# First step of a three-stage kernel: low halves of two weight matrices moved from VectorE to GpSimd

## The chip, the cores and the metric

One Trainium2 chip, of which the kernel uses one core. The metric is device time in microseconds (us) of one execution; lower is better. In what follows PE is TensorE (matrix products), DVE is VectorE, ACT is ScalarE, POOL is GpSimd and SP the engine that issues every DMA of this kernel.

## The reference

Four layers, each with a residual connection and a layer norm behind it: a Mamba-2 mixer, a ternary feed-forward layer, a gated linear recurrence, and a gated feed-forward layer with quantised weights. Only the first, the mixer, is touched here:

```python
zxbcdt = einsum('bld,di->bli', hidden_states, W_in)      # gate | xBC | dt
xBC = silu(conv4(xBC)); x, B, C = split(xBC)
dt = softplus(dt + dt_bias); dA = exp(dt * -exp(A_log))
h = h * dA + (dt * x) outer B;  y = h . C + D_skip * x   # scan over time
y = y * silu(gate)
y = y * rsqrt(mean(y * y) + EPS) * norm_w
out = einsum('bld,do->blo', y, W_out)                    # norm_w is folded into W_out's rows
```

The input has 2 sequences of 1024 tokens with 512 features; the mixer is 1024 wide inside, with 16 heads.

## The kernel before

`mamba2` runs the mixer in `NS = 8` steps of 256 tokens (`C = 2` chunks of 128 per step, the two sequences taken in turn). Every engine has a program of its own, written out by hand as a list of calls in a Python function (`sync`, `gpsimd`, `scalar`, `vector`, `tensor`); an engine runs its list strictly in order, and semaphores tie the lists together. So the order of the calls is the order of the work.

Matrix products keep nearly full precision by splitting each operand into a high half (rounded to the fast format) and a low half (the rest), and adding three products: high x high, high x low, low x high (`three`). The weights come from HBM in thirteen `pieces` through four staging buffers: 0 is the B/C/dt weight, 1 to 4 the x weight, 5 to 8 the gate weight (`NX = 5`, `NG = 9`), 9 to 12 the output weight (`NW = 13`). For each piece ACT makes the high half (`high_piece`) and DVE the low half as staged minus high (`low_piece`, L586; for the output weights the norm weight is multiplied in on both sides, L397, L398 and L589). A buffer is loaded again when its low half is made. The four buffers share their memory with `ygh` and `ygl`, the halves of the mixer's result, so the first `high_y` waits until all thirteen low halves exist.

In a step the names that matter here are: `x_proj(s, p)` and `gate(s, p)`, projections on PE (p = 0 to 3, L814); `evict` (L450, L453), by which ACT empties the projection's PSUM banks into `xpre` and `xs`; `conv_pair` (L650), six taps on DVE per pair of blocks; `steps_in` (L613), the copy of dt that PE's `gram` (L834, L836) and ACT's `tokens` wait for; `gram` on ACT (L431, L433), which waits for PE's; `scan` (L675), `weigh` (L682), `mix` (L690), `cumulate` (L661, L666) on DVE; `turn(1)`, the next step's input, on ACT (L404) and DVE (L603); `own_heads` (L488) on ACT; `update` (L698), `output` (L706), `gating` (L713) and `low` (L719) on DVE; `high_y` (L441) on ACT; `out_proj` on PE (L814 with `woh`, `wol`). In the first step POOL has only `halos` to do, four tiny copies (L359 to L363).

Of the kernel before, what the change touches and what calls it, by code (L numbers as in the profile page):

```python
# [8 lines left out]
F32 = mybir.dt.float32  # L9
# [80 lines left out]
def mamba2(nc, signals, psum, ident, powers, x_in, x_turned, x_out, da_d, c_d, w_x, w_bc, w_gate, w_out, conv, head_terms, d_skip, norm_w, fill, space, following):  # L90
# [8 lines left out]
    B = 2  # L99
# [16 lines left out]
    def sem(name):  # L116
        return signals("a_" + name)
# [63 lines left out]

    s_small, s_const, s_prep = sem("small"), sem("const"), sem("prep")
    s_stage = [sem(f"stage{i}") for i in range(4)]
    s_whi, s_wlo = sem("whi"), sem("wlo")
    s_x, s_xr, s_st = ([sem(f"{n}{j}") for j in range(C)] for n in ("x", "xr", "st"))
    s_xh, s_xl = sem("xh"), sem("xl")
    s_bp, s_bcr, s_bacc, s_bconv, s_bhalo, s_cs = (sem(n) for n in ("bp", "bcr", "bacc", "bconv", "bhalo", "cs"))
# [45 lines left out]
    def sync(sp, following_stage):  # L233
# [76 lines left out]
    def gpsimd(pool, following_stage):  # L310
# [42 lines left out]
            order(pool.tensor_tensor(mv[:, j, 3:4], mv[:, j, 0:1], powers[:, 3:4], ALU.mult))  # L353
            pool.tensor_tensor(mv[:, j, 3:4], mv[:, j, 3:4], mv[:, j, 2:3], ALU.mult).then_inc(s_std, 1)

        def halos(s):
            b, other = s % B, (s + 1) % B
            pool.wait_ge(s_bconv, s + 1)
            order(pool.tensor_copy(bcarry[:, b, :], bcr[:, T:T + HALO]))  # L359
            pool.tensor_copy(bcr[:, 0:HALO], bcarry[:, other, :]).then_inc(s_bhalo, 1)  # L360
            pool.wait_ge(s_xc, M * (s + 1))
            order(pool.tensor_copy(carry[:, b], xpre[:, :, T:T + HALO]))
            pool.tensor_copy(xpre[:, :, 0:HALO], carry[:, other]).then_inc(s_halo, 1)  # L363

        for s in range(NS):
            if s:
                tree(C * s - 2)
                scale(C * s - 2)
                tree(C * s - 1)
                norm(C * s - 2)  # L370
            else:
                pool.wait_ge(s_small, 64)
            if s + 1 < NS:
                halos(s)
            if s:
                scale(C * s - 1)
                norm(C * s - 1)
# [10 lines left out]
    def scalar(act, following_stage):  # L388
        order = Order(act, s_act)

        def high_piece(i):
            _, hi, _, _, m = pieces[i]
            act.wait_ge(s_stage[i % 4], 16 * (i // 4 + 1))
            if m is None:
                act.activation(hi, staged(i), ACT.Copy).then_inc(s_whi, 1)
            else:
                act.activation(hi[:, 0, :], staged(i)[:, 0, :], ACT.Copy, scale=nrm[:, m:m + 1])  # L397
                act.activation(hi[:, 1, :], staged(i)[:, 1, :], ACT.Copy, scale=nrm[:, m + 1:m + 2]).then_inc(s_whi, 1)  # L398

        def turn(s):  # L400
            wait(act, s_gate, 4 * s)
# [176 lines left out]
    def vector(dve, following_stage):  # L578
# [1 line left out]
        scanned = {}  # L580

        def low_piece(i):
            _, hi, lo, _, m = pieces[i]
            dve.wait_ge(s_whi, i + 1)
            if m is None:
                dve.tensor_tensor(lo, staged(i), hi.bitcast(F32), ALU.subtract).then_inc(s_wlo, 1)  # L586
            else:
                for k in range(2):
                    ins = dve.scalar_tensor_tensor(out=lo[:, k, :], in0=staged(i)[:, k, :], scalar=nrm[:, m + k:m + k + 1],  # L589
                                                   in1=hi[:, k, :].bitcast(F32), op0=ALU.mult, op1=ALU.subtract)  # L590
                ins.then_inc(s_wlo, 1)
# [216 lines left out]
    def tensor(pe, following_stage):  # L808
# [130 lines left out]
        for s in range(NS):  # L939
# [35 lines left out]
            if s + 1 < NS:  # L975
# [1063 lines left out]
```

## Time and profile before

| | |
|---|---|
| median of 3 runs | 1096.08 us (1095.99 to 1096.73) |
| span of the profiled execution, first to last instruction | 1094.3 us |
| what lies around the span (median less span) | 1.8 us |
| PE busy | 1044.5 us, 95% of the span |
| DVE, ACT, POOL busy | 713.3, 575.2, 345.0 us |
| mean granted PE clock | 0.986 of full speed |

The span is what the trace can explain; a shift of its end is taken to be a shift of the run's time. PE's busy share says that whatever makes PE wait anywhere makes the kernel longer by as much, and that nothing else does.

### The profile page before, as it was taken

What the parts mean: (1) busy time and instruction counts of PE and PEld (TensorE: products, weight loads), DVE (VectorE), ACT (ScalarE), POOL (GpSimd) and SP (SyncE); (2) the same over time, 40 slices, a digit from 0 to 9 for tenths busy, and PEclk for the clock granted to TensorE, in tenths of its full rate; (3) what the DMA queues carried; (4) which work ended last, traced back from release to release, by engine and by line L of the source; (5) the groups of instructions that cost most, each with busy time, mean ns of one, the idle gap of its engine ahead of it and who ended that gap; (6) DMA issues with size and microseconds to landing.
All of it is one profiled execution on the core that took longest, in us unless ns stands there. A gap on an engine that the chain in (4) does not pass through costs nothing.

```text
span 1094.3 us, 17779 instructions
## 1 busy us (share of the span) xinstructions
PE 1044.5 (95%) x6784; PEld 915.4 (84%) x6784; DVE 713.3 (65%) x1217; ACT 575.2 (53%) x1189; POOL 345.0 (32%) x465
## 2 busy tenths in 40 slices
PE   5889999999999978999999999899999999999997
PEld 5869899998989966899999999788888888888886
DVE  5989999999998988576677688844341142233123
ACT  6867786876878664566656665563203312321320
POOL 2013324241442414443444354233213312321331
PEclk9989999999999989999999999999999999999999
DMA  7420322404122452401110111325011012001001
GB/s 248 163 91 24 131 64 88 141 11 150 50 104 82 147 197 65 163 1 40 40 39 2 39 40 33 133 96 211 1 50 66 1 39 77 0 13 65 1 1 58
DMA packets 44404, 81.18 MB, mean 74 GB/s; under 512 B 7200, under 2 KB 17312, under 8 KB 42272
## 3 DMA queue, kind: packets, MB, share of 16 engines
q1 hardware_dynamic: 44320, 80.05, 21.5%
q8 instruction: 54, 0.88, 0.3%
q14 instruction: 30, 0.25, 0.1%
HBM read 67.18 MB, written 12.85 MB: 73 GB/s over the span
## 4 chain that ended last, share of the span: by engine, by line
PE 75%; DVE 11%; ACT 7%; POOL 3%; issue 2%; DMA 2%; SPq 0%; POOLq 0%; DVEq 0%; ACTq 0%
PE banks L814 25%; PE banks L1866 21%; PE banks L1879 11%; PE banks L1514 7%; PE banks L1482 3%; PE banks L930 2%; DVE c_gx L1373 1%; PE banks L922 1%; DVE c_cv L1349 1%; PE banks L907 1%; PE banks L878 1%; ACT c_a L1248 1%; DVE c_mu L1364 1%; DVE c_gx L1370 1%; DVE c_xb L1328 1%
## 5 line engine op out<-in xcount | busy, mean ns | idle before, releaser
L1766 ACT ACTIVATE d_sg<-banks,d_gs 128x512 f32<-128x512 f32 x64 | 44.0, 688 | 224.9 <-PE banks L1866 224.9
L1809 DVE SCALAR_TENSOR_TENSOR d_h<-banks,d_us,d_sg 128x512 f32<-128x512 f32 x64 | 48.0, 750 | 163.7 <-PE banks L1866 151.4
L1740 POOL TENSOR_TENSOR d_hl<-d_h,d_hh 128x512 fp32r<-128x512 f32 x64 | 83.3, 1302 | 158.2 <-ACT d_hh L1770 158.1
L1879 PE MATMUL banks<-d_wd,d_hh 128*128 128x512 f32 x256 | 101.1, 395 | 0.0
L1879 PE MATMUL banks<-d_wd,d_hl 128*128 128x512 f32 x256 | 100.9, 394 | 0.0
L650 DVE SCALAR_TENSOR_TENSOR a_xs<-a_xpre,a_cvec,a_xs 128x256 f32<-128x256 f32 x192 | 92.2, 544 | 0.0
L814 PE MATMUL banks<-a_xth,a_wxh 128*128 128x256 f32 x256 | 75.4, 295 | 3.3 <-ACT a_xs L453 3.3
L675 DVE TENSOR_TENSOR_SCAN a_L<-a_L,a_ident 128x512 f32<-128x512 f32 x64 | 74.7, 1210 | 0.5
L814 PE MATMUL banks<-a_xth,a_wgh 128*128 128x256 f32 x256 | 73.9, 289 | 0.4 <-ACT a_sg L482 0.4
L340 POOL TENSOR_TENSOR a_sg<-a_sg 128x512 f32<-128x512 f32 x16 | 20.8, 1303 | 168.1 <-ACT a_sg L445 168.1
L814 PE MATMUL banks<-a_xtl,a_wxh 128*128 128x256 f32 x256 | 73.2, 286 | 0.0
L814 PE MATMUL banks<-a_xth,a_wxl 128*128 128x256 f32 x256 | 73.1, 286 | 0.0
L814 PE MATMUL banks<-a_xth,a_wgl 128*128 128x256 f32 x256 | 71.9, 281 | 0.0
L814 PE MATMUL banks<-a_xtl,a_wgh 128*128 128x256 f32 x256 | 71.8, 281 | 0.0
L814 PE MATMUL banks<-a_woh,a_ygh 128*128 128x512 f32 x128 | 55.1, 431 | 10.7 <-DVE a_ygl L719 10.7
L469 ACT ACTIVATE a_xdt<-banks,a_dt 128x64 f32<-128x64 f32 x256 | 56.7, 360 | 16.1 <-PE banks L878 16.1
L1879 PEld LDWEIGHTS banks<-d_wd,d_hl 128*128 128x128 f32 x256 | 48.1, 188 | 11.2
L1879 PEld LDWEIGHTS banks<-d_wd,d_hh 128*128 128x128 f32 x256 | 48.2, 188 | 11.0
L814 PEld LDWEIGHTS banks<-a_xth,a_wxh 128*128 128x128 f32 x256 | 49.8, 194 | 7.4 <-issue 3.9
L814 PE MATMUL banks<-a_wol,a_ygh 128*128 128x512 f32 x128 | 52.5, 410 | 0.0
L814 PE MATMUL banks<-a_woh,a_ygl 128*128 128x512 f32 x128 | 52.3, 408 | 0.0
L1866 PE MATMUL banks<-d_xtl,d_wg_late 128*128 128x512 f32 x128 | 51.5, 402 | 0.0
(272 smaller groups left out, 3114.3 us busy)
## 6 DMA issues: line engine op xcount, KB each, us to landing
a_L<-decays SPq DMA_DIRECT2D x16, 1024.0 KB, 4.7
a_xf<-in_x_turned SPq DMA_DIRECT2D x16, 256.0 KB, 3.7
a_xr<-in_x SPq DMA_DIRECT2D x16, 256.0 KB, 2.8
tokens<-a_xr SPq DMA_DIRECT2D x16, 256.0 KB, 2.1
c_xb<-tokens SPq DMA_DIRECT2D x16, 256.0 KB, 3.1
d_xin<-tokens SPq DMA_DIRECT2D x16, 256.0 KB, 5.0
d_r<-tokens SPq DMA_DIRECT2D x16, 256.0 KB, 2.7
d_wd_codes<-in_down_w SPq DMA_DIRECT2D x4, 1024.0 KB, 9.3
```

What stands on the lines that cost most here:

```text
L469: ins = act.activation(xdt[:, j, h * HD:(h + 1) * HD], ps_t[:, q % 2, 2 * j + i // 2, i % 2 * HD:(i % 2 + 1) * HD], ACT.Copy, scale=dt[:, ...
L650: ins = dve.scalar_tensor_tensor(out=out, in0=xpre[:, m, k:k + T], scalar=cvec[:, m, k:k + 1], in1=out, op0=ALU.mult, op1=ALU.add)
L675: scanned[j] = order.mark(dve.tensor_tensor_scan(own, own, ident4.rearrange("p h t -> p (h t)"), 0.0, ALU.mult, ALU.add))
L814: last = pe.matmul(out, lhs(i, k), rhs(c, k), start=(k, i, c) == (0, 0, 0), stop=(k, i) == (n - 1, 1))
L930: last = pe.matmul(ps_y[rows(i % 2), r, 2 * g + i // 2, :], xdt[:, j, h * HD:(h + 1) * HD], L[j][:, h, :], start=False, stop=True, skip_gr ...
L1482: done = pe.matmul(ps_x, x[:, k, cols(j)], wp[:, k, :], start=i == 0, stop=i == 3 * KD - 1)
L1514: done = pe.matmul(ps_x[:, q, m % 2, :], wp[:, k, m * P:(m + 1) * P], x[:, k, :], start=i == 0, stop=i == 3 * KD - 1)
L1740: pool.tensor_tensor(hl[:, m, :], h32[:, m % 2, :], hh[:, m, :].bitcast(F32), ALU.subtract).then_inc(s_hl, 1)
L1766: act.activation(sg[:, m % 2, :], ps_g[:, m % 2, :], ACT.Silu, scale=gs[:, m:m + 1]).then_inc(s_sg, 1)
L1809: dve.scalar_tensor_tensor(out=h32[:, m % 2, :], in0=ps_u[:, m % 2, :], scalar=us[:, m:m + 1], in1=sg[:, m % 2, :], op0=ALU.mult, op1=ALU. ...
L1866: ins = pe.matmul(out[:, m % 2, :], w(k, m), x[:, k, :], start=(k == 0 and x is xth), stop=(k == KD - 1 and x is xtl))
L1879: ins = pe.matmul(ps_o[:, c % 2, :], h[:, m, cols(c)], wd[:, m, :], start=(m == 0 and h is hh), stop=(m == M - 1 and h is hl))
```

## The change

All of it lies in the first step (s = 0):

- The low halves of the gate pieces (5 to 8) are made on POOL instead of DVE, between the two parts of `halos`, which is split into `bc_halos` and `halos`.
- The output pieces (9 to 12) are first multiplied by the norm weight on POOL, in place in the staging buffer, two halves each (`scale_piece`); ACT then makes the high half with one plain copy, and POOL the low half with one subtraction.
- ACT's high halves of the output pieces move from the end of the step to right behind `own_heads(0)`.
- ACT's `evict(0, 1)` moves ahead of the high halves of pieces 5 and 6.
- `out_proj(0)` waits for six low halves in its first half and for eight in its second; `high_y(0)` still waits for all eight.

```diff
+        def scale_piece(i):
+            m = pieces[i][4]
+            pool.wait_ge(s_stage[i % 4], 16 * (i // 4 + 1))
+            for k in range(2):
+                own = staged(i)[:, k, :]
+                ins = pool.tensor_scalar(own, own, nrm[:, m + k:m + k + 1], 1.0, ALU.mult, ALU.mult)
+            ins.then_inc(s_scaled, 1)
+
+        def low_piece(i):
+            _, hi, lo, _, _ = pieces[i]
+            pool.wait_ge(s_whi, i + 1)
+            pool.tensor_tensor(lo, staged(i), hi.bitcast(F32), ALU.subtract).then_inc(s_plo, 1)
...
             if s + 1 < NS:
+                bc_halos(s)
+                if s == 0:
+                    for i in range(NX, NG):
+                        low_piece(i)
                 halos(s)
+            if s == 0:
+                for i in range(NG, NW):
+                    scale_piece(i)
+                for i in range(NG, NW):
+                    low_piece(i)
...
             if n == 0:
-                act.wait_ge(s_wlo, NW)
+                act.wait_ge(s_plo, NW - NX)
...
+        evict(0, 1)
         high_piece(NX)
         high_piece(NX + 1)
-        evict(0, 1)
         high_piece(NX + 2)
         high_piece(NX + 3)
...
             own_heads(C * s)
+            if s == 0:
+                for i in range(NG, NW):
+                    high_piece(i)
...
-            if s == 0:
-                for i in range(NG, NW):
-                    high_piece(i)
             high_y(C * s)
...
             if s:
                 low(C * s - 1)
-            else:
-                low_piece(NX)
-                low_piece(NX + 1)
             conv_pair(s, 1)
-            if s == 0:
-                low_piece(NX + 2)
-                low_piece(NX + 3)
-            else:
+            if s:
                 mean_sq(C * s - 2)
...
             output(C * s + 1, 1)
-            if s == 0:
-                for i in range(NG, NW):
-                    low_piece(i)
             low(C * s)
```

What stands on POOL in the first step now, between the memsets of the start and the `tree` of the second step (wgl and wol are low halves, wgh and woh high halves, stage the staging buffers):

```order
L370 TENSOR_TENSOR a_wgl<-a_stage_95,a_wgh 128x4x256 [waits a_whi]
L370 TENSOR_TENSOR a_wgl<-a_stage_96,a_wgh 128x4x256 [waits a_whi]
L370 TENSOR_TENSOR a_wgl<-a_stage_97,a_wgh 128x4x256 [waits a_whi]
L370 TENSOR_TENSOR a_wgl<-a_stage_94,a_wgh 128x4x256 [waits a_whi]
L381 COPY a_carry<-a_xpre 128x24 [waits a_xc]
L382 COPY a_xpre<-a_carry 128x8x3 [waits a_pool_order]
L364 TENSOR_SCALAR a_stage_95<-a_stage_95,a_nrm 128x512 [waits a_stage1]
```

The four rows of L370 with wgl stand between the two parts of `halos`, and the first of eight rows of `scale_piece` (L364) behind them. From the last of those eight to the second step's `tree` the list reads:

```order
L364 TENSOR_SCALAR a_stage_94<-a_stage_94,a_nrm 128x512 [waits a_stage0]
L364 TENSOR_SCALAR a_stage_94<-a_stage_94,a_nrm 128x512
L370 TENSOR_TENSOR a_wol<-a_stage_95,a_woh 128x1024 [waits a_whi]
L370 TENSOR_TENSOR a_wol<-a_stage_96,a_woh 128x1024 [waits a_whi]
L370 TENSOR_TENSOR a_wol<-a_stage_97,a_woh 128x1024 [waits a_whi]
L370 TENSOR_TENSOR a_wol<-a_stage_94,a_woh 128x1024 [waits a_whi]
L343 TENSOR_TENSOR a_sg<-a_sg 128x4x128 [waits a_sq]
L344 TENSOR_TENSOR a_sg<-a_sg 128x2x128 [waits a_pool_order]
```

Before, the row of L362 (the first copy of `halos`) followed directly on that of L360, and the `tree` on L363; all the rows with wgl, wol and TENSOR_SCALAR are new on POOL.

DVE before, from the taps of `conv_pair(0, 0)` to `steps_in(0)`:

```order
L650 SCALAR_TENSOR_TENSOR a_xs_81<-a_xpre,a_cvec,a_xs_81 128x256 [waits a_dve_order] x4
L586 TENSOR_TENSOR a_wgl<-a_stage_95,a_wgh 128x4x256 [waits a_whi]
L586 TENSOR_TENSOR a_wgl<-a_stage_96,a_wgh 128x4x256 [waits a_whi]
L650 SCALAR_TENSOR_TENSOR a_xs_81<-a_xpre,a_cvec,a_xs_81 128x256 [waits a_acc,a_pre]
L650 SCALAR_TENSOR_TENSOR a_xs_81<-a_xpre,a_cvec,a_xs_81 128x256 [waits a_acc]
L650 SCALAR_TENSOR_TENSOR a_xs_81<-a_xpre,a_cvec,a_xs_81 128x256 [waits a_dve_order] x4
L586 TENSOR_TENSOR a_wgl<-a_stage_97,a_wgh 128x4x256 [waits a_whi]
L586 TENSOR_TENSOR a_wgl<-a_stage_94,a_wgh 128x4x256 [waits a_whi]
L650 SCALAR_TENSOR_TENSOR a_xs_81<-a_xpre,a_cvec,a_xs_81 128x256 [waits a_acc,a_pre]
L650 SCALAR_TENSOR_TENSOR a_xs_81<-a_xpre,a_cvec,a_xs_81 128x256 [waits a_acc]
L650 SCALAR_TENSOR_TENSOR a_xs_81<-a_xpre,a_cvec,a_xs_81 128x256 [waits a_dve_order] x4
L613 COPY a_dt<-banks 128x32 [waits a_zt]
```

and now the same piece of its list:

```order
L671 SCALAR_TENSOR_TENSOR a_xs_81<-a_xpre,a_cvec,a_xs_81 128x256 [waits a_dve_order] x4
L671 SCALAR_TENSOR_TENSOR a_xs_81<-a_xpre,a_cvec,a_xs_81 128x256 [waits a_acc,a_pre]
L671 SCALAR_TENSOR_TENSOR a_xs_81<-a_xpre,a_cvec,a_xs_81 128x256 [waits a_acc]
L671 SCALAR_TENSOR_TENSOR a_xs_81<-a_xpre,a_cvec,a_xs_81 128x256 [waits a_dve_order] x4
L671 SCALAR_TENSOR_TENSOR a_xs_81<-a_xpre,a_cvec,a_xs_81 128x256 [waits a_acc,a_pre]
L671 SCALAR_TENSOR_TENSOR a_xs_81<-a_xpre,a_cvec,a_xs_81 128x256 [waits a_acc]
L671 SCALAR_TENSOR_TENSOR a_xs_81<-a_xpre,a_cvec,a_xs_81 128x256 [waits a_dve_order] x4
L634 COPY a_dt<-banks 128x32 [waits a_zt]
```

The four rows of L586 are gone, so that the taps of the second and third pair follow on those of the first, with `steps_in` (L613 before, L634 now) behind them as it was.

ACT before, from the last row of `decay(0)` (L421) on; L395 is a high piece, L450 and L453 are an `evict`:

```order
L421 ACTIVATE a_sending<-a_turning,a_terms 16x256 [waits a_prep]
L395 ACTIVATE a_wgh<-a_stage_95 128x4x256 [waits a_stage1]
L395 ACTIVATE a_wgh<-a_stage_96 128x4x256 [waits a_stage2]
L450 ACTIVATE a_xpre<-banks 128x2x256 [waits a_xp]
L453 ACTIVATE a_xs_81<-banks,a_cvec 128x256 x2
L395 ACTIVATE a_wgh<-a_stage_97 128x4x256 [waits a_stage3]
L395 ACTIVATE a_wgh<-a_stage_94 128x4x256 [waits a_stage0]
L450 ACTIVATE a_xpre<-banks 128x2x256 [waits a_xp]
```

and now (L448 is `decay(0)`, L477 and L480 are the `evict`, L425 is a high piece):

```order
L448 ACTIVATE a_sending<-a_turning,a_terms 16x256 [waits a_prep]
L477 ACTIVATE a_xpre<-banks 128x2x256 [waits a_xp]
L480 ACTIVATE a_xs_81<-banks,a_cvec 128x256 x2
L425 ACTIVATE a_wgh<-a_stage_95 128x4x256 [waits a_stage1]
L425 ACTIVATE a_wgh<-a_stage_96 128x4x256 [waits a_stage2]
L425 ACTIVATE a_wgh<-a_stage_97 128x4x256 [waits a_stage3]
L425 ACTIVATE a_wgh<-a_stage_94 128x4x256 [waits a_stage0]
L477 ACTIVATE a_xpre<-banks 128x2x256 [waits a_xp]
```

`evict(0, 1)` stood third behind two high pieces and stands first now, with the four high pieces of the gate weights in one run between it and `evict(0, 2)`. Further down ACT's list four rows of L425 with woh, each waiting for `s_scaled`, now stand between `own_heads(0)` and `bc(1)`; before, eight rows of half the size (L397, L398) stood ahead of `high_y(0)`.

## Rows read from the trace of the kernel before

**Rows 1.** The page, part 1: engine, busy us, share of the span, instructions.

```profile
PE 1044.5 (95%) x6784; PEld 915.4 (84%) x6784; DVE 713.3 (65%) x1217; ACT 575.2 (53%) x1189; POOL 345.0 (32%) x465
```

**Rows 2.** The chain that ended last, 63 to 80 us: start, us, what.

```profile
63.77 0.69 DVE a_xs L706
64.46 5.31 DVE a_wol L589 x8
...
69.79 1.06 ACT a_ygh L441
...
70.88 1.24 DVE a_ygl L719
...
72.16 7.92 PE banks L814 x24
```

**Rows 3.** Timeline of PE: start, us, instruction, [idle before <- releaser].

```profile
25.45 0.45 PE L814 MATMUL banks<-a_xth,a_wxh 128*128 128x256 f32 x1 [3.29 <-ACT a_xs L453]
...
33.67 0.29 PE L834 MATMUL banks<-ident,a_turning 16*128 16x16 f32 x2
...
50.05 1.97 PE L930 MATMUL banks<-a_L,a_xdt 128*64 128x128 f32 x32
...
72.16 0.80 PE L814 MATMUL banks<-a_woh,a_ygh 128*128 128x512 f32 x1 [5.40 <-DVE a_ygl L719]
...
77.14 0.39 PE L814 MATMUL banks<-a_woh,a_ygh 128*128 128x512 f32 x1
...
79.69 0.39 PE L814 MATMUL banks<-a_woh,a_ygl 128*128 128x512 f32 x1
```

**Rows 4.** Windows on PE: stretch, length, busy us by engine, granted clock, DMA.

```profile
42.10:47.95 5.85, 5.85 (x49) 5.72 (x49) 4.82 (x10) 5.64 (x18) 0.00 (x0) 1.00 0.78 286
69.94:76.76 6.82, 4.60 (x11) 3.64 (x12) 5.88 (x8) 5.62 (x8) 3.48 (x3) 0.50 0.05 14
```

**Rows 5.** Timeline of ACT, 20 to 52 us.

```profile
21.77 2.00 ACT L395 ACTIVATE a_wgh<-a_stage 128x1024 fp32r<-128x1024 f32 x2
...
34.54 0.20 ACT L431 ACTIVATE a_btok<-banks 128x32 f32<-128x32 f32 x1 [1.72 <-PE banks L836]
...
48.55 1.14 ACT L404 ACTIVATE a_xth<-a_xf 128x512 fp32r<-128x512 f32 x2
```

**Rows 6.** Timeline of DVE, 20 to 64 us.

```profile
27.51 2.35 DVE L586 TENSOR_TENSOR a_wgl<-a_stage,a_wgh 128x1024 fp32r<-128x1024 f32 x2
...
32.26 2.45 DVE L650 SCALAR_TENSOR_TENSOR a_xs<-a_xpre,a_cvec,a_xs 128x256 f32<-128x256 f32 x6
...
49.20 1.29 DVE L603 TENSOR_TENSOR a_xtl<-a_xf,a_xth 128x512 fp32r<-128x512 f32 x2 [2.18 <-ACT a_xth L404]
...
58.87 1.21 DVE L713 TENSOR_TENSOR a_xs<-a_xs,a_sg 128x1024 f32<-128x1024 f32 x1
61.87 0.88 DVE L698 SCALAR_TENSOR_TENSOR a_S<-a_S,a_et,a_tmp 128x256 f32<-128x256 f32 x2 [1.79 <-PE banks L922]
```

**Rows 7.** Groups of POOL by form: busy us, mean ns of one | idle before.

```profile
L1189 POOL TENSOR_TENSOR c_gx<-c_gx,c_cv 128x1024 f32<-128x1024 f32 x8 | 19.3, 2411 | 37.3 <-ACT c_gx L1239 37.3
...
L326 POOL CAST a_ident<-ident 128x128 bf16<-128x128 f32 x4 | 1.0, 296 | 0.1
```

**Rows 8.** POOL beside DVE, 118 to 123 us, and POOL at 18.50 us.

```profile
18.50 2.25 POOL L359 COPY a_bcarry<-a_bcr 64x3 f32<-64x3 f32 x1 [13.63 <-DVE a_turning L595]
...
118.99 1.28 POOL L340 TENSOR_TENSOR a_sg<-a_sg 128x512 f32<-128x512 f32 x1 [18.37 <-ACT a_sg L445]
...
119.24 2.12 DVE L719 TENSOR_TENSOR a_ygl<-a_xs,a_ygh 128x1024 fp32r<-128x1024 f32 x1
...
120.35 1.61 POOL L341 TENSOR_TENSOR a_sg<-a_sg 128x256 f32<-128x256 f32 x1
```

**Rows 9.** Output weights: when issued, and in the DMA view the time to landing.

```profile
37.86 1.96 SPq L241 DMA_DIRECT2D a_stage<-in_w_out  x4
...
a_stage<-in_w_out SPq DMA_DIRECT2D x4, 512.0 KB, 5.2
```

More of the change, by code:

```diff
@@ L183, in mamba2 @@
     s_stage = [sem(f"stage{i}") for i in range(4)]
-    s_whi, s_wlo = sem("whi"), sem("wlo")
+    s_whi, s_wlo, s_plo, s_scaled = sem("whi"), sem("wlo"), sem("plo"), sem("scaled")
     s_x, s_xr, s_st = ([sem(f"{n}{j}") for j in range(C)] for n in ("x", "xr", "st"))
@@ L239, in load_piece @@
         def load_piece(i):
-            wait(sp, s_wlo, min(i - 3, NW))
+            if i >= NG:
+                sp.wait_ge(s_plo, min(i, NW) - NX - 3 if i < NW else NW - NX)
+            else:
+                wait(sp, s_wlo, i - 3)
             sp.dma_start(staged(i), pieces[i][0]).then_inc(s_stage[i % 4], 16)
@@ L354, in norm, with bc_halos @@
             pool.tensor_tensor(mv[:, j, 3:4], mv[:, j, 3:4], mv[:, j, 2:3], ALU.mult).then_inc(s_std, 1)
-        def halos(s):
+        def scale_piece(i):
[9 more added lines that the diff above has]
+            pool.tensor_tensor(lo, staged(i), hi.bitcast(F32), ALU.subtract).then_inc(s_plo, 1)
+        def bc_halos(s):
             b, other = s % B, (s + 1) % B
@@ L360, in halos @@
             pool.tensor_copy(bcr[:, 0:HALO], bcarry[:, other, :]).then_inc(s_bhalo, 1)
+        def halos(s):
+            b, other = s % B, (s + 1) % B
             pool.wait_ge(s_xc, M * (s + 1))
@@ L392, in high_piece @@
             _, hi, _, _, m = pieces[i]
-            act.wait_ge(s_stage[i % 4], 16 * (i // 4 + 1))
             if m is None:
-                act.activation(hi, staged(i), ACT.Copy).then_inc(s_whi, 1)
+                act.wait_ge(s_stage[i % 4], 16 * (i // 4 + 1))
             else:
-                act.activation(hi[:, 0, :], staged(i)[:, 0, :], ACT.Copy, scale=nrm[:, m:m + 1])
-                act.activation(hi[:, 1, :], staged(i)[:, 1, :], ACT.Copy, scale=nrm[:, m + 1:m + 2]).then_inc(s_whi, 1)
+                act.wait_ge(s_scaled, i - NG + 1)
+            act.activation(hi, staged(i), ACT.Copy).then_inc(s_whi, 1)
         def turn(s):
@@ L582, in low_piece @@
         def low_piece(i):
-            _, hi, lo, _, m = pieces[i]
+            _, hi, lo, _, _ = pieces[i]
             dve.wait_ge(s_whi, i + 1)
-            if m is None:
-                dve.tensor_tensor(lo, staged(i), hi.bitcast(F32), ALU.subtract).then_inc(s_wlo, 1)
-            else:
[L588 to L591, printed above, removed]
+            dve.tensor_tensor(lo, staged(i), hi.bitcast(F32), ALU.subtract).then_inc(s_wlo, 1)
         def taps(dst, src, vec, done):
@@ L736, in vector @@
                 low(C * s - 1)
-            else:
-                low_piece(NX)
-                low_piece(NX + 1)
             conv_pair(s, 1)
-            if s == 0:
-                low_piece(NX + 2)
-                low_piece(NX + 3)
-            else:
+            if s:
                 mean_sq(C * s - 2)
@@ L847, in out_proj @@
                     pe.wait_ge(s_ya, R * (n + 1))
-                if n == 0:
-                    pe.wait_ge(s_wlo, NW)
+            if n == 0:
+                pe.wait_ge(s_plo, NG - NX + 2 * half + 2)
             last = three(ps_o[j], lambda i, k: y[i][:, k, :], lambda c, k: wo[c][:, k, :], 4 * half, 4 * half + 4, M)
@@ L882, in gate @@
             if s == 0:
-                pe.wait_ge(s_wlo, NX + 1 + p)
+                pe.wait_ge(s_plo, 1 + p)
             if p < 2:
@@ L992, in mamba2 @@
                       "st": [Again(s_st[j], 16 * NS) for j in range(C)], "r": [Again(s_xr[j], 16 * NS) for j in range(C)]}}
-    split = [(s_wlo, NW + 1 + i) for i in range(len(following))]
+    split = [(s_wlo, NX + 1 + i) for i in range(len(following))]
     return (sync, gpsimd, scalar, vector, tensor), last, split, (scan_at, scan_end, sb.end, at_xf, at_xs)
```

## The prediction

> **What bounds the kernel now.** I read the page's first part, then the chain of waits, then PE's timeline around the first step. PE is busy for 95% of the span [rows 1], and the chain runs over PE from 72.16 on [rows 2]. PE's timeline shows no further idle worth naming in the steps that follow, so a shift of `out_proj(0)` is carried to the end one to one. The time can come only from PE's idle before that: 3.29 us ahead of `x_proj(0, 3)`, which waits for ACT's `evict(0, 1)`, and 5.40 us ahead of `out_proj(0)`, from 66.76 to 72.16 [rows 3]. The chain says what the second is made of: DVE's second `output` ends at 64.46, its four output pieces take 5.31 us, `high_y(0)` 1.06, `low(0)` 1.24 [rows 2]. A further term lies behind that idle: there PE ran at the lower clock level (granted 0.50, which is 1.2 GHz), 4.60 us for 11 products, 0.42 each [rows 4]. Later products of the same shape, eleven from 77.14 to 79.69, stand 0.232 apart [rows 3], so the lower level cost 11 x 0.19 = 2.1 us.
>
> So the change takes out 5.31 us of DVE work that stands on the chain, and 4.7 us (two rows of 2.35) of gate pieces ahead of it [rows 2, 6]. The question is what the same work does on POOL.
>
> **Part 1: `evict(0, 1)` sooner.** Two high pieces, 2.00 us, go from ahead of it to behind it [rows 5]: `x_proj(0, 3)` starts at 23.4 instead of 25.45, its idle falls from 3.29 to about 1.3, and its clock should stay up. This earns nothing by itself. The four high pieces and `evict(0, 2)` end when they did, as ACT has no gap there, and PE has to wait for these (`gate(0, 0)`, then the turned x). PE's idle moves, its end doesn't.
>
> **Part 2: POOL beside DVE.** One POOL subtraction of 128x1024 takes 2.41 us [rows 7], twice DVE's. What counts more is what it does to DVE. The trace has the two engines side by side: POOL L340 runs from 118.99 to 120.27, and DVE's L719, issued at 119.24, takes 2.12 us instead of the 1.24 it takes alone [rows 2], that is, it ends 1.09 behind POOL's end; POOL's next, L341, ends 0.60 behind DVE's [rows 8]. Both have two operands in SBUF. They run one after the other, in turn, each for its whole length, less about 0.15 (1.24 - 1.09) at each change of hands. Against it stands one row: POOL's tiny copy at 18.50 took 2.25 us beside DVE's taps, as if DVE kept its turn over six instructions [rows 8]. I take alternation, as the rows at 119 are full-size operands like those of the change.
>
> The Trainium skill ("SBUF — State Buffer", Who interferes with whom) says that a VectorE instruction with two SBUF inputs contends with a GpSimd instruction that reads SBUF, that whoever issues first holds the shared pair for the whole instruction, and that issue order and not the op's shape decides. The rows at 119 agree; the row at 18.50 doesn't. By that rule the sum is the one below (+3.8); by the row at 18.50 it would be about zero.
>
> **Gate pieces.** `evict` takes 1.6 (23.77 to 25.4 before), so the first high piece ends at 21.8 + 1.6 + 1.0 = 24.4 [rows 3, 5]. POOL's four, with one tap of DVE (2.45 / 6 = 0.41, [rows 6]) let in after each, take 4 x (2.41 + 0.41 - 0.30) = 10.1 and end at about 34.4. The third pair's taps can't start before `evict(0, 2)`, at about 29 as before, so the first of POOL's pieces lie beside the second pair and beside idle of DVE. DVE has done the second pair and two taps of the third by then, and needs four more: `steps_in` at 36.0 instead of 32.3, and the last pair ends at 38.5 instead of 34.7 [rows 6], although DVE has 4.7 us less to do. Bounds: 2.3 if the pieces lie wholly in DVE's idle, 5 if nothing overlaps. PE's `gram(0)` waits for `steps_in`: 36.1 instead of 33.67 [rows 3]. ACT's `gram(0)` at 34.54 follows it, and ACT then runs nearly without a gap to `turn(1)` at 48.55 [rows 5]; +2.4 makes that 51.0, ended 52.1.
>
> **Scaling.** Eight one-input operations of 128x512, of a kind that the trace of before doesn't have. Above: 1.28 us, a two-input operation of that size [rows 8]. Below: two-input operations of 512 and 1024 (1.28, 2.41) give 0.15 fixed and 0.28 per 128 elements; the cast of 128, 0.296 [rows 7], then has 0.146 per 128 elements, so 0.73 for 512. I take 0.8, nearer to the row with one input. The Trainium skill ("GPSIMD Engine Reference", 3.1) has a one-input loop over 512 elements at 0.769 us at best, about the same. The output weights are issued from 37.86 on and land 5.2 us later [rows 9], so POOL scales from about 43 on, in turn with DVE's scans and `mix`. DVE's work up to `turn(1)` is 47.02 (49.20 less the 2.18 of idle) - 34.7 = 12.3 us [rows 6]: 38.5 + 12.3 = 50.8, and about half of the eight, 4 x 0.8 = 3.2 us, fall between its instructions rather than beside operations on PSUM or its wait: `turn(1)` on DVE at T = 54.0 instead of 49.2. Bounds: T = 52.1, ACT's `turn(1)`, if scaling is hidden; T = 58, if all eight at 0.9 or more stand in DVE's way.
>
> **Output pieces.** ACT's high pieces follow `own_heads(0)`, about 53 to 57, ahead of `bc(1)`; the eight old ones behind `evict(1, 1)` are gone. From T on POOL makes four low pieces, 4 x 2.41 = 9.64 us. DVE has 10.88 us of work from `turn(1)` to the end of `gating`, 49.20 to 60.08, without idle, nearly all with two SBUF operands [rows 6]; so all four fit in between its instructions: `gating` ends at T + 20.5 = 74.5, `mix` 1.2 before, at 73.3. DVE then still has an update (0.88), two `output` (0.69 each) and `low(0)` (1.24): 74.5 + 3.5 = 78.0 [rows 2, 6]. PE says the same: the products of the second chunk (L930) wait for `mix` and take 1.97 [rows 3], and `x_proj(1, 2)` behind them takes half of 5.85 [rows 4]: 73.3 + 2.0 + 2.9 = 78.2. `high_y(0)`, which waits for the low pieces, is at 74.6 and no longer last.
>
> **Sum.** `out_proj(0)` at 78.0 instead of 72.16: +5.9. It now comes right behind `x_proj(1, 2)`, so its 2.1 us at the lower clock are saved: **+3.8**. PE's idle moves ahead of the second chunk's products, where DVE's `weigh` and `mix` are late; if the clock falls there, some of the 2.1 comes back. The profiled execution's span, 1094.3, plus 1.8 around it, is the median, so **1096.1 + 3.8 = 1099.9**. With T = 52.1 it is +1.9; with T = 58, +7.8. Within 0.2%, 2.2 us, this kernel's times can't be told from no change.
>
> **Rivals.**
> 1. *Alternation holds but scaling is hidden or cheap* (T = 52 to 52.4): +1.9 to 2.2, 1098, just "same". For it: DVE waited 2.18 us before `turn(1)` [rows 6]. Against: that wait is filled already by the gate pieces. Chance 0.17.
> 2. *Dear*: scaling near 1.28, or two POOL operations in a row before DVE gets its turn, or the clock falls behind the new idle (+2.1): +6 to +8, 1102 to 1104. For it: the clock was down behind the idle of 5.40 [rows 4]. Chance 0.22.
> 3. *DVE keeps its turn, as at 18.50*: POOL's pieces get only DVE's gaps (before `evict(0, 2)`, the 2.18, the 1.79 [rows 6]). DVE is then 10 us lighter, but the low pieces finish late, in the wait before `low(0)` at the earliest: gain and loss cancel within 2 us, 1094 to 1098. Chance 0.13.
> 4. *The other side: POOL's operations don't hold DVE up.* Then DVE is relieved of 5.31 us on the chain, POOL's last low piece is done by about 62, and `out_proj(0)` stands right behind `x_proj(1, 2)` at 66.8: -5.4 and -2.1, together -7.5, 1088.6. It decides itself at one number: a tap beside a POOL subtraction of 0.41, not over 2 us. Against it: [rows 8]. Part of it, POOL's work falling mostly beside DVE's operations on PSUM, gives 1091 to 1094. Chance 0.12.
> 5. *The move of `evict(0, 1)` does nothing*: is in the sum at zero already.
>
> **Chances.** The sum as it stands (1098.3 to 1101.5) 0.36; its own range is that. The time predicted is 1099.9. The range for 8 in 10 leaves out most of rival 4 and the end of rival 2: 1093.5 to 1104.0. Faster by over 0.2% (below 1093.9): rival 4, 0.12. Within 0.2%: rivals 1 and 3, less what of rival 1 exceeds 1098.3: 0.28. Slower: the rest, 0.60.
>
> **What would show it.** `x_proj(0, 3)` at 23.4 with granted clock 1.00, and a wait of PE behind it; POOL's subtractions near 2.4 us and DVE taps between them of 2 us and more; `steps_in` near 36; TENSOR_SCALAR near 0.8; `turn(1)` on DVE at 52 to 58; `gating`'s end near 74; no idle, or little, ahead of `out_proj(0)`, at 78. It would be wrong if taps beside POOL's subtractions stay at 0.41 (rival 4), if these last much longer than 2.4 while DVE's stay short (rival 3), or if PE's idle behind 55 us brings the lower clock to `out_proj(0)` again (rival 2).

## The result, and the profile after

The changed kernel is a little slower: ratio 1.0029 to the kernel before, 95% interval 1.0017 to 1.0042, that is +3.2 us (+1.9 to +4.6) on 1095.9. Medians of 12 runs each are 1097.53 and 1095.91, which by themselves differ by only 1.6 us. The changed kernel's single executions lie far apart (1095.4 to 1103.6), so its one profiled execution (span 1095.0) carries less than the ratio does. The forecast was +3.8 and "slower".

Of the page after, the engines' busy times, the row that answers to [rows 1]: POOL has 36 us more, DVE 6.5 us more although work was taken from it.

```profile
PE 1047.5 (96%) x6784; PEld 917.4 (84%) x6784; DVE 719.8 (66%) x1205; ACT 574.5 (52%) x1185; POOL 380.8 (35%) x481
```

PE's timeline of the first step after (compare [rows 3]):

```profile
22.48 0.55 PE L826 MATMUL banks<-a_xth,a_wxh 128*128 128x256 f32 x1 [2.24 <-ACT a_xs L480]
...
35.57 0.27 PE L846 MATMUL banks<-ident,a_turning 16*128 16x16 f32 x2 [3.11 <-DVE a_dt L634]
...
69.33 3.11 PE L942 MATMUL banks<-a_L,a_xdt 128*64 128x128 f32 x32 [2.22 <-DVE a_L L711]
...
75.77 0.39 PE L826 MATMUL banks<-a_woh,a_ygh 128*128 128x512 f32 x1
...
81.78 0.38 PE L871 MATMUL banks<-a_ones,a_sg 128*128 128x1 f32 x2 [0.30 <-POOL a_sg L345]
```

`x_proj(0, 3)` starts 3 us sooner, as meant, and nothing comes of it: PE then stands 3.11 us before `gram(0)`, which waits for DVE's `steps_in`. `out_proj(0)` starts at 75.77 instead of 72.16 and has no idle before it; its products stand 0.232 us apart from the first on (76.00 follows 75.77), so the 2.1 us at the lower clock level are saved there. The last row is `sum_sq(0)` behind `out_proj(0)`; it waits 0.30 us for POOL's `tree` (the sum of squares that it finishes).

The granted clock in three stretches of the first step after (stretch, length, busy us by engine, clock, DMA):

```profile
22.15:25.56 3.41, 3.08 (x14) 3.11 (x15) 3.41 (x5) 3.41 (x5) 2.19 (x1) 0.51 0.28 80
36.00:42.00 6.00, 3.88 (x18) 3.19 (x18) 5.97 (x10) 5.22 (x22) 2.29 (x2) 0.50 0.41 96
42.00:48.00 6.00, 6.00 (x37) 6.00 (x37) 5.79 (x8) 5.54 (x22) 4.93 (x4) 0.66 0.96 364
```

The clock is the third number from the end. It was 0.51, 0.50 and 0.66: PE ran wholly or in part at the lower level ahead of `gram(0)`'s wait and again behind it, where before [rows 4] it had 1.00 from 42.10 to 47.95.

POOL after, from the gate pieces to the first row of its `tree`:

```profile
23.37 10.09 POOL L370 TENSOR_TENSOR a_wgl<-a_stage,a_wgh 128x1024 fp32r<-128x1024 f32 x4 [2.21 <-ACT a_wgh L425]
...
43.07 9.28 POOL L364 TENSOR_SCALAR a_stage<-a_stage,a_nrm 128x512 f32<-128x512 f32 x8 [2.87 <-DMA a_stage<-in_w_out]
56.06 10.78 POOL L370 TENSOR_TENSOR a_wol<-a_stage,a_woh 128x1024 fp32r<-128x1024 f32 x4 [3.72 <-ACT a_woh L425]
73.73 5.71 POOL L343 TENSOR_TENSOR a_sg<-a_sg 128x512 f32<-128x512 f32 x1 [6.89 <-ACT a_sg L472]
```

DVE after (compare [rows 6]):

```profile
21.98 13.33 DVE L671 SCALAR_TENSOR_TENSOR a_xs<-a_xpre,a_cvec,a_xs 128x256 f32<-128x256 f32 x12 [1.12 <-ACT a_xs L480]
35.24 0.18 DVE L634 COPY a_dt<-banks 128x32 f32<-128x32 f32 x1
...
45.35 3.14 DVE L682 TENSOR_TENSOR_SCAN a_ex<-a_ex,a_zero 128x128 f32<-128x128 f32 x4
...
50.28 3.13 DVE L696 TENSOR_TENSOR_SCAN a_L<-a_L,a_ident 128x512 f32<-128x512 f32 x2
53.52 1.29 DVE L624 TENSOR_TENSOR a_xtl<-a_xf,a_xth 128x512 fp32r<-128x512 f32 x2
...
57.17 2.38 DVE L703 TENSOR_TENSOR a_bw<-a_btok,a_L 128x256 f32<-128x256 f32 x1
59.47 5.13 DVE L719 SCALAR_TENSOR_TENSOR a_S<-a_S,a_et,a_tmp 128x256 f32<-128x256 f32 x2
64.53 1.28 DVE L727 TENSOR_TENSOR a_xs<-banks,a_xs 128x512 f32<-128x512 f32 x2
...
70.34 1.21 DVE L734 TENSOR_TENSOR a_xs<-a_xs,a_sg 128x1024 f32<-128x1024 f32 x1
```

Twelve taps take 13.33 us (with a wait of their own inside), POOL's four subtractions beside them 2.52 each. `turn(1)` is at 53.52 instead of 49.20. Beside the output pieces `weigh` (L703) takes 2.38 and the two updates (L719) 5.13; the same instructions without POOL beside them take 0.43 and 0.88, as the rows of a run below show. `output` on PSUM (L727) keeps its 1.28.

The chain that ended last, pieces of it (start, us, what):

```profile
41.09 5.12 PE banks L826 x24
...
46.65 5.69 PE banks L826 x48
...
52.86 0.57 ACT a_xth L431
```

It comes to `turn(1)` over PE's gates and ACT, not over DVE beside the scaling: 24 products in 5.12 us, 0.213 each, against 0.122 (5.85 for 48) in [rows 4]. The two are close: ACT's first half of `turn(1)` ends at 53.43 (52.86 + 0.57), DVE's scans ahead of its own `turn(1)` at 53.41 (50.28 + 3.13).

### The profile page after: what moved, and what is told of

Same layout as the page of the kernel before. It is cut to its first block, busy times and chain, and to the rows that moved or that the text cites. A ratio compares the mean times of both kernels' runs of the same rounds, so it can differ in the third digit from the quotient of the medians.

```text
span 1095.0 us, 17779 instructions
## 1 busy us (share of the span) xinstructions
PE 1047.5 (96%) x6784; PEld 917.4 (84%) x6784; DVE 719.8 (66%) x1205; ACT 574.5 (52%) x1185; POOL 380.8 (35%) x481
## 4 chain that ended last, share of the span: by engine, by line
PE 74%; DVE 10%; ACT 6%; POOL 3%; issue 3%; DMA 2%; SPq 1%; POOLq 0%; DVEq 0%; ACTq 0%
PE banks L826 23%; PE banks L1878 21%; PE banks L1891 11%; PE banks L1526 8%; PE banks L1494 4%; PE banks L942 2%; PE banks L890 1%; DVE c_gx L1385 1%; PE banks L934 1%; PE banks L919 1%; DVE a_xs L671 1%; DVE c_cv L1361 1%; DMA c_xb<-tokens 1%; ACT c_a L1260 1%; DVE c_xb L1340 1%
## 5 line engine op out<-in xcount | busy, mean ns | idle before, releaser
L671 DVE SCALAR_TENSOR_TENSOR a_xs<-a_xpre,a_cvec,a_xs 128x256 f32<-128x256 f32 x192 | 100.6, 590 | 1.1 <-ACT a_xs L480 1.1
L343 POOL TENSOR_TENSOR a_sg<-a_sg 128x512 f32<-128x512 f32 x16 | 25.2, 1573 | 138.4 <-ACT a_sg L472 138.4
```

Of the source, the lines that this page charges most:

```text
L343: order(pool.tensor_tensor(sq[:, 0:4], sq[:, 0:4], sq[:, 4:8], ALU.add))
L671: ins = dve.scalar_tensor_tensor(out=out, in0=xpre[:, m, k:k + T], scalar=cvec[:, m, k:k + 1], in1=out, op0=ALU.mult, op1=ALU.add)
```

## The experiments

**The theories.** A: a POOL operation that reads SBUF and a DVE operation with two SBUF operands exclude each other, so POOL's work is paid for on DVE. B, the rival: nothing is held up; POOL is only slower, its results come late, and others wait for them. Every ratio below is to the kernel before on the same chip, and every start or wait is read from one execution of the run. "As A has it" means that A's expectation was met.

**1. The evict alone.**

```diff
+        evict(0, 1)
         high_piece(NX)
         high_piece(NX + 1)
-        evict(0, 1)
```

> The kernel before with evict(0, 1) moved ahead of the high halves of pieces 5 and 6, nothing else. By both theories x_proj(0, 3) starts near 22.5 to 23.5 instead of 25.45 and nothing is gained: DVE's first gate piece now waits 0.5 us longer for its high half, and ACT has no gap. Expected 1096.3, within 1 us of the kernel before; out_proj(0) at 72 to 72.8.

Measured: 0.9996 (0.9984 to 1.0008), no change. `x_proj(0, 3)` started at 21.90, and the idle won came back as 1.92 us before `gate(0, 0)` and at later places. Part 1 of the prediction stands: the move earns nothing.

**2. The gate pieces alone on POOL** (with the evict; output pieces as before on ACT and DVE). On POOL the new calls are those of the change; what goes on DVE, against the kernel before (cut):

```diff
-            else:
-                low_piece(NX)
-                low_piece(NX + 1)
             conv_pair(s, 1)
-            if s == 0:
-                low_piece(NX + 2)
-                low_piece(NX + 3)
```

> Only the gate pieces on POOL (with evict(0, 1) first); the output pieces stay as before on ACT and DVE. Theory A (a POOL operation that reads SBUF holds off DVE's operations with two SBUF operands, in turn): DVE's twelve taps of the second and third pair take about 13 us as in the changed kernel instead of 9.7 with the four pieces among them, steps_in near 35, out_proj(0) near 74.7 with about 5 us of idle and the low clock behind it as before: +2.5, 1098.4. Theory B (nothing is held off; POOL is only slow, and its results come late): taps stay at 0.41, steps_in at about 30.5, out_proj(0) 1.5 us sooner: 1094.5.

Measured: 1.0034 (1.0021 to 1.0047), as A has it. DVE:

```profile
21.95 13.33 DVE L675 SCALAR_TENSOR_TENSOR a_xs<-a_xpre,a_cvec,a_xs 128x256 f32<-128x256 f32 x12 [1.96 <-ACT a_xs L478]
...
52.67 1.29 DVE L628 TENSOR_TENSOR a_xtl<-a_xf,a_xth 128x512 fp32r<-128x512 f32 x2 [2.60 <-ACT a_xth L429]
```

The taps are those of the changed kernel to a hundredth, and `turn(1)` is at 52.67, though there is no scaling here; DVE waited 2.60 us for ACT. So this part alone makes a loss as large as that of the whole change, and in its trace the loss goes over the late `gram(0)` (ACT's part at 36.37 instead of 34.54), PE at the lower clock (0.50 from 40 to 44 us), and ACT's `turn(1)` (52.01 instead of 48.55). How much of the lower clock the late `gram(0)` brings is not shown: run 3 has it there without one.

**3. The output pieces alone on POOL** (gate pieces and evict as before; POOL's `scale_piece` and `low_piece` for 9 to 12 as in the change).

> Only the output pieces on POOL (scaling and low halves), ACT's high halves early; gate pieces and evict(0, 1) as before. Theory A: turn(1) on DVE 1 to 2 us later, then about 7 us of POOL's subtractions stand between DVE's instructions, against 5.3 us that leave the chain and 1.8 of waiting that is filled: out_proj(0) near 73.7, right behind x_proj(1, 2) and at the full clock: net about -0.5, 1095.5. Theory B: DVE is 5.3 us lighter and POOL done by 65: out_proj(0) at 67 at the full clock, -7, 1089.

Measured: 1.0002 (0.9989 to 1.0014), as A has it; B's -7 us is far off. DVE:

```profile
50.94 1.29 DVE L621 TENSOR_TENSOR a_xtl<-a_xf,a_xth 128x512 fp32r<-128x512 f32 x2 [4.08 <-ACT a_xth L428]
...
54.59 2.38 DVE L700 TENSOR_TENSOR a_bw<-a_btok,a_L 128x256 f32<-128x256 f32 x1
56.89 5.13 DVE L716 SCALAR_TENSOR_TENSOR a_S<-a_S,a_et,a_tmp 128x256 f32<-128x256 f32 x2
```

The same 2.38 and 5.13. `turn(1)` was late here too, but not through the scaling: DVE waited 4.08 us for ACT, and ACT for PE, which was at the lower clock although `gram(0)` was not late (stretch, length, busy us by engine, clock, DMA):

```profile
36.00:40.00 4.00, 2.50 (x13) 2.44 (x13) 3.79 (x5) 4.00 (x18) 0.00 (x0) 0.56 0.14 33
40.00:44.00 4.00, 4.00 (x23) 4.00 (x23) 3.90 (x10) 3.71 (x13) 0.92 (x1) 0.59 0.98 304
```

`out_proj(0)` started at 73.20, without idle and at the full clock. What leaves the chain (5.31 us, and the clock behind the idle) on one side, POOL's subtractions between DVE's instructions and the late `turn(1)` on the other, about cancel.

**4. POOL as busy, but only writing.** Each subtraction becomes memsets (writes of a constant) on the same tile; the scaling stays. The low halves of the gate and output weights are zero, so the sums lack these products' values, not their time.

```diff
-            pool.tensor_tensor(lo, staged(i), hi.bitcast(F32), ALU.subtract).then_inc(s_plo, 1)
+            flat = lo.bitcast(F32)
+            order(pool.memset(flat, 0.0))
+            order(pool.memset(flat, 0.0))
+            pool.memset(flat[:, 0:lo.shape[1] // 2, :], 0.0).then_inc(s_plo, 1)
```

> The changed kernel with each of POOL's eight subtractions replaced by memsets on the same tile that last about as long (0.97 + 0.97 + 0.5 us): they write and don't read, and the low halves of these weights are zero. The scaling stays. Theory A: taps beside them take 0.41 again, steps_in near 31, gating done by about 62, out_proj(0) right behind x_proj(1, 2) at 66 to 68 with little idle: -5 to -7, 1089 to 1091. Theory B (POOL's length, not its reads): as the changed kernel, 1097 to 1099.

Measured: 0.9940 (0.9926 to 0.9954), -6.6 us, as A has it. POOL, the memsets for one piece, and DVE beside them:

```profile
23.63 0.95 POOL L371 MEMSET a_wgl<- 128x1024 f32 x1 [2.19 <-ACT a_wgh L428]
24.64 0.95 POOL L372 MEMSET a_wgl<- 128x1024 f32 x1
25.65 0.53 POOL L373 MEMSET a_wgl<- 128x512 f32 x1
```

```profile
22.28 2.46 DVE L674 SCALAR_TENSOR_TENSOR a_xs<-a_xpre,a_cvec,a_xs 128x256 f32<-128x256 f32 x6 [1.12 <-ACT a_xs L483]
27.46 2.46 DVE L674 SCALAR_TENSOR_TENSOR a_xs<-a_xpre,a_cvec,a_xs 128x256 f32<-128x256 f32 x6 [2.72 <-ACT a_xs L483]
...
53.56 0.43 DVE L706 TENSOR_TENSOR a_bw<-a_btok,a_L 128x256 f32<-128x256 f32 x1
53.90 0.88 DVE L722 SCALAR_TENSOR_TENSOR a_S<-a_S,a_et,a_tmp 128x256 f32<-128x256 f32 x2
```

2.5 us for a piece, as the subtractions took, and DVE's six taps take 2.46 again; `weigh` and the updates 0.43 and 0.88. `steps_in` came at 29.84, and `out_proj(0)` behind `x_proj(1, 2)`, on PE:

```profile
67.16 0.49 PE L829 MATMUL banks<-a_woh,a_ygh 128*128 128x512 f32 x1
```

This is the run that decides between A and B: the same length on POOL costs these instructions of DVE nothing if POOL doesn't read. The zeros did not make PE faster: the products of `out_proj(0)` stand 0.23 us apart here too.

**5. Little scaling**: the norm weight is applied to one column of each half instead of 512, so it is missing from the other columns of the output weights.

```diff
-                own = staged(i)[:, k, :]
+                own = staged(i)[:, k, 0:1]
```

> The changed kernel with POOL's eight scalings cut from 512 columns to one each (norm weight applied to the first column alone). In the changed kernel they took 9.28 us and held DVE's scans, copy and cumulate off by 3.4 us, up to turn(1) at 53.5. If DVE is what turn(1) waits for, it comes 2.5 to 3.4 us sooner and so does all behind it: -2.5 against the changed kernel, about +0.7 against the kernel before. If ACT's turn (52.86, behind PE's gates at the low clock) is as late as DVE, only 0.6 is gained: about +2.6.

Measured: 1.0013 (0.9998 to 1.0028), between the two expectations. DVE's `turn(1)`:

```profile
52.70 1.29 DVE L624 TENSOR_TENSOR a_xtl<-a_xf,a_xth 128x512 fp32r<-128x512 f32 x2 [2.70 <-ACT a_xth L431]
```

DVE was ready and waited 2.70 us for ACT. In the changed kernel, then, two things were late to `turn(1)` at the same time: DVE with the scaling and ACT behind PE's gates (both 53.4). Taking one away gains 0.8 us there. The ratio is better than that of the changed kernel by 1.8 us, but the two intervals overlap.

**6. `steps_in` sooner** in the changed kernel, to take away the late `gram(0)`.

```diff
+            if s == 0:
+                steps_in(0)
             conv_pair(s, 2)
-            if s == 0:
-                steps_in(0)
-            else:
+            if s:
```

> The changed kernel with steps_in(0) ahead of the third conv pair instead of behind it, so that POOL's subtractions don't hold it up. Expected in both cases: PE's idle of 3.11 us ahead of gram(0) falls below 1 us and the clock stays up behind it, ACT's turn(1) comes 2 us or more sooner. If DVE's own list sets turn(1) (theory A: 3.4 us of scaling and the late taps stand in it), the time stays at that of the changed kernel, +3 against the kernel before; if the late gram and the clock behind it set it, +1.

Measured: 1.0049 (1.0034 to 1.0064), +5.4 us, slower than both expectations. The wait before `gram(0)` did go, and ACT's `turn(1)` came at 48.48, 4.4 us sooner. But ACT's high halves came sooner with it, so POOL began its output pieces at 51.68, ahead of DVE's `turn(1)`. POOL, then DVE:

```profile
51.68 11.32 POOL L370 TENSOR_TENSOR a_wol<-a_stage,a_woh 128x1024 fp32r<-128x1024 f32 x4 [0.65 <-ACT a_woh L425]
```

```profile
50.54 4.81 DVE L696 TENSOR_TENSOR_SCAN a_L<-a_L,a_ident 128x512 f32<-128x512 f32 x2
55.28 5.51 DVE L624 TENSOR_TENSOR a_xtl<-a_xf,a_xth 128x512 fp32r<-128x512 f32 x2
```

`turn(1)`, which the next projection waits for, took 5.51 us instead of 1.29. What POOL's work costs depends on which DVE instructions it meets.

**7. The same aim without POOL.** DVE makes all low halves again, two of the output pieces in its 1.8 us of waiting behind `gating(0)`; `high_y(0)` waits only for the piece (12) whose staging buffer it overwrites. Of the diff to the kernel before the calls alone are shown, without the waits that go with the new order.

```diff
             own_heads(C * s)
+            if s == 0:
+                high_piece(NG + 3)
+                high_piece(NG + 1)
...
             gating(C * s)
+            if s == 0:
+                low_piece(NG + 3)
+                low_piece(NG + 1)
             update(C * s + 1)
...
-                for i in range(NG, NW):
-                    low_piece(i)
+                low_piece(NG)
             low(C * s)
+            if s == 0:
+                low_piece(NG + 2)
```

> The kernel before, nothing on POOL: two output pieces' high halves on ACT right behind own_heads(0), their low halves on DVE right behind gating(0), in the 1.8 us in which it waited; the other two as before, but one ahead of low(0) and one behind it, and high_y(0), whose tile shares its memory with one staging buffer alone, waiting for that one. Expected: out_proj(0) at 66.5 to 68 instead of 72.16 and right behind x_proj(1, 2), the clock up: -5 and -2, 1087 if the kernel before is at 1094. If conv_bc(1) on DVE is held up by ACT's two pieces ahead of bc(1), 1 us less is gained.

Measured: 1.0005 (0.9993 to 1.0017): nothing, where -7 us were expected. PE, POOL and DVE:

```profile
65.91 0.50 PE L823 MATMUL banks<-a_woh,a_ygh 128*128 128x512 f32 x1 [0.45 <-DVE a_ygl L724]
...
76.81 0.58 PE L868 MATMUL banks<-a_ones,a_sg 128*128 128x1 f32 x2 [5.12 <-POOL a_sg L342]
```

```profile
65.30 10.13 POOL L340 TENSOR_TENSOR a_sg<-a_sg 128x512 f32<-128x512 f32 x1 [30.58 <-ACT a_sg L445]
```

```profile
65.78 1.40 DVE L592 SCALAR_TENSOR_TENSOR a_wol<-a_stage,a_nrm,a_woh 128x512 fp32r<-128x512 f32 x2
67.11 0.17 DVE L616 COPY a_dt<-banks 128x32 f32<-128x32 f32 x1
67.21 1.20 DVE L716 TENSOR_TENSOR a_xs<-a_xs,a_sg 128x1024 f32<-128x1024 f32 x1
68.34 2.45 DVE L653 SCALAR_TENSOR_TENSOR a_xs<-a_xpre,a_cvec,a_xs 128x256 f32<-128x256 f32 x6
70.72 1.20 DVE L724 TENSOR_TENSOR a_ygl<-a_xs,a_ygh 128x1024 fp32r<-128x1024 f32 x1
71.85 2.44 DVE L653 SCALAR_TENSOR_TENSOR a_xs<-a_xpre,a_cvec,a_xs 128x256 f32<-128x256 f32 x6
77.43 0.16 DVE L621 TENSOR_SCALAR a_rs<-banks 128x1 f32<-128x1 f32 x1 [3.13 <-PE banks L868]
```

`out_proj(0)` came at 65.91, 6.2 us sooner, as expected, and the time was given back behind it. POOL's `tree`, 1.28 us alone [rows 8], was issued at 65.30, while DVE was at `low(0)`, and took 10.13 us: DVE's instructions followed each other without a gap to 74.29 (71.85 + 2.44), and POOL, done with it at 75.43, got its turn only when DVE waited. PE stood 5.12 us before `sum_sq(0)` and ran `x_proj(1, 3)` behind it at 0.54 of the full clock, 5.1 us instead of 2.9; DVE's wait was for that same sum. So the exclusion works both ways, and PE's wait had only moved.

**8. As 7, with a new order of the gate pieces too** (`evict(0, 1)` first, `steps_in` ahead of the last two pieces).

> As e8_out_gaps, and in the gate part evict(0, 1) first, evict(0, 2) ahead of the last two high pieces, and DVE's gate pieces behind the second pair and behind steps_in, so that steps_in comes at 29.5 instead of 32.2. Expected: ACT's gram 1.5 us sooner, turn(1) 1 to 1.7 us sooner, the time 1 to 1.5 us below e8_out_gaps.

Measured: 0.9996 (0.9984 to 1.0008), no gain over run 7, whose loss it shares; `turn(1)` on DVE was at 49.10, against 47.88 in run 7, so the gate part did not do what was expected either (PE waited 2.94 us for ACT's silu and had the lower clock behind it).

**9. As 7, PE's `sum_sq(0)` behind other work.**

```diff
-                sum_sq(C * s - 2)
+                if s > 1:
+                    sum_sq(C * s - 2)
...
                 out_proj(C * s - 1, 0)
+                if s == 1:
+                    sum_sq(C * s - 2)
```

> e8_out_gaps with PE's sum_sq(0) in the second step moved behind x_proj(1, 3), gram(1) and the first half of out_proj(1). In e8 POOL's tree came during an unbroken run of DVE operations and took 10.13 us instead of 1.3, and PE stood 5.12 us before sum_sq(0). If that wait is where the 8 us won at out_proj(0) went, PE has other work until the tree is done (76.8) and the gain is kept: -5 to -7, 1088 to 1090. If something else gives it back (DVE's wait for the same sum, ACT), it stays within 1.5 us of e8_out_gaps.

Measured: 0.9971 (0.9961 to 0.9981), -3.2 us: PE's wait is gone, but the tree still takes 10.14 us and DVE then waits 4.18 for the sum, so about half of the 6.2 us is kept, less than the -5 to -7 that were expected.

**10. As 7, DVE gives way**: one wait behind its last output piece.

```diff
             if s == 0:
                 low_piece(NG + 2)
+                dve.wait_ge(s_tree, 1)
```

> e8_out_gaps with DVE waiting for POOL's tree behind its last output piece, so that POOL gets its turn there. Theory A (POOL waits as long as DVE's operations follow each other without a gap): the tree ends about 2.5 us behind the last piece, near 69.7, sum_sq(0) follows out_proj(0) without a wait, DVE loses 2.5 us that it had as a wait of 3.1 later: -6 to -8, 1087 to 1089. If POOL's tree is slow for another reason, DVE is held up as well and the time is that of e8 or worse.

Measured: 0.9952 (0.9937 to 0.9966), -5.3 us (1089.86 against 1095.22): faster than both kernels. POOL, DVE, PE:

```profile
65.77 3.05 POOL L340 TENSOR_TENSOR a_sg<-a_sg 128x512 f32<-128x512 f32 x1 [30.58 <-ACT a_sg L445]
```

```profile
70.21 0.19 DVE L616 COPY a_dt<-banks 128x32 f32<-128x32 f32 x1 [2.55 <-POOL a_sg L342]
```

```profile
66.39 0.50 PE L824 MATMUL banks<-a_woh,a_ygh 128*128 128x512 f32 x1 [0.49 <-DVE a_ygl L724]
...
72.05 0.28 PE L869 MATMUL banks<-a_ones,a_sg 128*128 128x1 f32 x2
```

The gain is near to, but short of, the -6 to -8 that were expected. The tree's first step takes 3.05, DVE waits 2.55 and doesn't need the later wait of 3.13, and `sum_sq(0)` follows `out_proj(0)` at 72.05 instead of 76.81, with no wait.

## Why the prediction was right

**The mechanism holds.** POOL's reading operations hold up DVE's two-operand ones: shown by runs 2, 3 and, above all, 4. The Trainium skill ("SBUF — State Buffer", Who interferes with whom) says that a VectorE instruction with two SBUF inputs contends with GpSimd's reads, not with its writes. Run 4 agrees (taps of 0.41 beside memsets, of up to 2.6 beside subtractions). The same section of the Trainium skill says that issue order decides who blocks. The pieces at 23 to 33 us can be read so, POOL and DVE having every second turn; the `tree` of run 7 can't: it started at 65.30, ahead of 17 instructions of DVE, and waited for all of them.

**Part 1** (the evict earns nothing): right in its sum, wrong in saying that the clock should stay up. `x_proj(0, 3)` waited 2.24 us, not 1.3, and ran at 0.51.

**Gate pieces**: 10.09 us for POOL's four (10.1 forecast), `steps_in` at 35.24 (36.0), `gram(0)` at 35.57 (36.1), ACT's part of it 2.2 us late (2.4). What was missed is what follows: PE was at the lower clock from 36 to about 46 us, so that the gates ran late, and ACT's `turn(1)` came at 52.86 and not at 51.0. That, and not DVE, is what the chain of the changed kernel goes over. The late `gram(0)` stands ahead of it in the changed kernel and in run 2, but run 3 had much of that lower clock without it; so how much of it the change brings stays open.

**Scaling**: 9.28 us for the eight, which held DVE up by 3.4 us (3.2 forecast); DVE was free at 53.4 for `turn(1)` (54.0 forecast). The size was right, its weight was not: ACT was as late, and run 5 shows that taking nearly all of the scaling away gains only 0.8 us at `turn(1)`.

**Output pieces**, the term that was mis-sized: "all four fit in between" DVE's instructions, 9.64 us. They began at 56.06, 2.5 us behind T and not at it, as they waited for ACT's late high halves, and the last lay largely beside `output`, which works on PSUM. DVE lost 1.95 on `weigh`, 4.25 on the updates and 0.9 on L616, together 7.1 us; `gating` ended at 71.55 and not at 74.5, and `out_proj(0)` came at 75.77 and not at 78.0.

**The sum**: `out_proj(0)` came 3.6 us later, where 5.9 were forecast. The products of the second chunk (L942) ran 3.11 us instead of 1.97, behind 2.22 us of idle: the loss of clock that the prediction named as what might come back did so, by 1.1 us, and is in the 75.77. `out_proj(0)` itself took 2.2 us less than before (2.1 forecast). Behind it `sum_sq(0)` waited 0.30 us for a `tree` that took 5.71, and `x_proj(1, 3)` started at 82.16 instead of 80.19: +2.0, where +3.8 was forecast. The prediction had nothing for the `tree`, as it took a shift of `out_proj(0)` to be carried to the end one to one; run 7, where 6.2 us were won at `out_proj(0)` and nothing at the end, shows that this does not hold.

With PE's products compared one by one, the profiled execution keeps those +2.0 us up to the last layer (+2.0 to +2.3 at most places up to 645 us). That layer's first products (L1851 before, L1863 after), which the change doesn't touch, waited 2.18 us in the kernel before, and the stretch behind them (704.15 to 709) ran at a clock of 0.65; in the changed kernel they waited 0.81 and the stretch (706.39 to 711) ran at 1.00. So the spans differ by only 0.7. The ratio of the runs says +3.2, the medians +1.6. So the trace accounts for +2.0, and that the ratio lies as near to +3.8 as it does is in part luck: the changed kernel's executions spread over 8 us, and what sets them apart is not known.

**The rivals**: 4 (POOL holds nothing up) is refuted by the taps of 2.6 us and by run 4. 3 (DVE keeps its turn) did not happen at the pieces, but it is what the `tree` does in runs 7 to 9. Of 1 (scaling is cheap) and 2 (the clock falls behind the new idle) a part of each came true: scaling was worth 0.8 us at `turn(1)`, and the clock did fall, by 1.1 us on L942.

## What to carry to other kernels

An idle engine is only free for work that doesn't need what the busy engine needs: look in the trace for pairs of instructions of both engines that overlap in time, and compare the longer one with its length alone, before moving work. A subtraction moved from DVE to POOL can cost DVE more than it had cost itself (2.2 us for each tap that met one, against 1.2 for the piece), and which instructions it meets decides the price. Work moved into a gap of its own engine gained 5.3 us, but only once the other engine of the pair was given a turn. And an operation that starts sooner is worth nothing until the next wait behind it is known: in run 7 it was the `tree`.

## What was not expected of the hardware

POOL can wait behind DVE for as long as DVE's instructions follow each other without a gap: 10.13 us for an operation of 1.28, through 17 further instructions of DVE (run 7), and a deliberate wait of 2.55 us on DVE made the kernel faster by half a per cent (run 10). When a POOL operation is let in between two DVE operations, as at 23.4 in the changed kernel, and when it must wait for a gap, as at 65.3 in run 7, is not settled by these runs. The clearest pair is the first step of the same `tree`. In the changed kernel it started at 73.73, 0.26 us into DVE's `low(0)`, and took 5.71; in the kernel before it started at 71.88, 1.00 us into the same `low(0)` with the same two instructions behind it, and was let in:

```profile
71.88 1.37 POOL L340 TENSOR_TENSOR a_sg<-a_sg 128x512 f32<-128x512 f32 x1 [35.81 <-ACT a_sg L445]
```

PE's lower clock in the first step is not a matter of a long idle alone: an idle of 3.29 before `x_proj(0, 3)` had it behind it in the kernel before, one of 3.11 before `gram(0)` in the changed one, but in run 1, with no idle over 2 us between 22 and 40 us, PE still had 0.55 from 36 to 40 us.
